# Layer-1 attention: softmax weights transposed as two 64-row tiles into two banks

### What is the reference?

```python
        g = NHEADS // KVHEADS
        k = jnp.repeat(k, g, axis=2)
        v = jnp.repeat(v, g, axis=2)
        scores = jnp.einsum('bqhd,bkhd->bhqk', q, k) / np.float32(np.sqrt(HEAD_DIM))
        causal = jnp.tril(jnp.ones((S, S), bool))
        scores = jnp.where(causal[None, None], scores, jnp.float32(-1e+30))
        attn = jax.nn.softmax(scores, -1)
        o = jnp.einsum('bhqk,bkhd->bqhd', attn, v).reshape(B, S, NHEADS * HEAD_DIM)
        x = x + o @ wo
```

### What does the change do?

Each 128x128 transpose becomes two, of the upper and of the lower 64 query rows, with a 64x64 identity; they write the banks of two rings' entries, one emptied by ScalarE (rows 0 to 63 of each head) and one by VectorE (rows 64 to 127). Key tiles are handled in pairs (0 and 1, then 2 and 3), so that a bank holds 64 queries x 4 heads x up to 2 key tiles. Both engines copy for each pair, into places of 64 columns in `tf`, and `times` waits for both. The layout of `tf` is as before.

```diff
-            def parts(g, part):
+            def pair(g, part):
                 nb = g // 2 % 4 + 1
-                return range(0, (nb + 1) // 2) if part == 0 else range((nb + 1) // 2, nb)
-
-            def taker(g, j):
-                return (act, dve)[place[g, j] % 2]
+                return tuple(range(2 * part, min(2 * part + 2, nb)))
+
+            def halves(p, js):
+                return p[:, 0:256 * len(js)].rearrange("p (k x q) -> p k x q", x=4, q=64)
+
+            def spots(g, js, u):
+                c = place[g, js[0]] % 12
+                return tf[:, c:c + len(js), :].rearrange("p k (x q) -> p k x q", x=4)[:, :, :, 64 * u:64 * u + 64]
...
                 def turn(g, part):
-                    for j in parts(g, part):
-                        who = taker(g, j)
-                        p, old = TX.take(who, ("tf", g, j))
-                        vacate(e, old)
-                        if j == 0:
+                    js = pair(g, part)
+                    if js:
+                        banks = []
+                        for u, who in enumerate((act, dve)):
+                            p, old = TX.take(who, ("tf", g, part, u))
+                            vacate(e, old)
+                            banks.append(p)
+                        if part == 0:
                             e.wait_ge(pool_.sem, pool_.at(("p", 2 * g + 1)))
-                        for f in range(2):
-                            for r in range(2):
-                                e.transpose(p[:, 256 * f + 128 * r:256 * f + 128 * r + 128],
-                                            ef[:, (2 * g + f) % 7, r, 128 * j:128 * j + 128], ident[:]
-                                            ).then_inc(pe.sem, pe.mark(("tf", g, j)))
+                        for k, j in enumerate(js):
+                            for f in range(2):
+                                for r in range(2):
+                                    at = 256 * k + 128 * f + 64 * r
+                                    for u in range(2):
+                                        q_ = slice(64 * u, 64 * u + 64)
+                                        e.transpose(banks[u][:, at:at + 64],
+                                                    ef[q_, (2 * g + f) % 7, r, 128 * j:128 * j + 128], ident[q_, q_]
+                                                    ).then_inc(pe.sem, pe.mark(("tf", g, part, u)))
                     pe.mark(("tr", g), 0)
 
                 def times(J):
...
-                    for g, j in ((2 * J + 1, i), (2 * J + 1, i - 1) if i else (2 * J, 0)):
-                        who = taker(g, j)
-                        e.wait_ge(who.sem, who.at(("tf", g, j)))
+                    for u, who in enumerate((act, dve)):
+                        e.wait_ge(who.sem, who.at(("tf", 2 * J + 1, i // 2, u)))
...
                 def turn(g, part):
-                    for j in parts(g, part):
-                        c = place[g, j]
-                        if taker(g, j) is act:
-                            if c >= 12:
-                                e.wait_ge(pe.sem, pe.at(("pv", tiles[c - 12][0] // 2)))
-                            e.wait_ge(pe.sem, pe.at(("tf", g, j)))
-                            e.activation(tf[:, c % 12, :], TX.of(("tf", g, j)), ACT.Copy
-                                         ).then_inc(act.sem, act.mark(("tf", g, j)))
+                    js = pair(g, part)
+                    if js:
+                        c = place[g, js[-1]]
+                        if c >= 12:
+                            e.wait_ge(pe.sem, pe.at(("pv", tiles[c - 12][0] // 2)))
+                        e.wait_ge(pe.sem, pe.at(("tf", g, part, 0)))
+                        e.activation(spots(g, js, 0), halves(TX.of(("tf", g, part, 0)), js), ACT.Copy
+                                     ).then_inc(act.sem, act.mark(("tf", g, part, 0)))
```

More of the change, by code:

```diff
@@ L2580, in turn @@
                 def turn(g, part):
[L2581 to L2587, removed]
+                    js = pair(g, part)
+                    if js:
+                        c = place[g, js[-1]]
+                        if c >= 12:
+                            e.wait_ge(pe.sem, pe.at(("pv", tiles[c - 12][0] // 2)))
+                        e.wait_ge(pe.sem, pe.at(("tf", g, part, 1)))
+                        e.tensor_copy(spots(g, js, 1), halves(TX.of(("tf", g, part, 1)), js)
+                                      ).then_inc(dve.sem, dve.mark(("tf", g, part, 1)))
                 def collect(J):
```

### What did one profiled run look like?

The page is one execution under the profiler, slowest core; times in us unless marked ns, Lnnn a source line. Parts: engine busy times, 40 slices in busy tenths (PEclk is TensorE's granted clock), DMA queues, the critical chain, the costliest instruction groups (busy, mean ns, idle before and its releaser), DMA issues.

```text
span 4817.8 us, 68819 instructions
## 1 busy us (share of the span) xinstructions
PE 4180.9 (87%) x22595; PEld 2504.9 (52%) x22595; DVE 3262.8 (68%) x9188; ACT 1926.9 (40%) x4463; POOL 1459.5 (30%) x1241
## 2 busy tenths in 40 slices
PE   5788888888888996998868899999999989969996
PEld 3444444444444543775534445554455545548885
DVE  7878788878787883567746586777767686643334
ACT  1253435343434443322225455555555555521211
POOL 0000000000000001334015564546555564635553
PEclk7899899899999998999989999999999999989998
DMA  5112121212211114872127421212111111138998
GB/s 116 23 29 43 23 42 27 38 27 40 39 31 27 31 16 139 264 211 78 44 74 100 71 59 34 61 34 59 46 46 54 44 56 40 47 95 234 236 237 238
DMA packets 322027, 380.04 MB, mean 79 GB/s; under 512 B 161126, under 2 KB 237182, under 8 KB 320542
## 3 DMA queue, kind: packets, MB, share of 16 engines
q1 hardware_dynamic: 275610, 301.62, 24.1%
q0 software_dynamic: 41952, 72.71, 8.3%
q10 hardware_dynamic: 4112, 1.32, 0.2%
HBM read 233.95 MB, written 94.77 MB: 68 GB/s over the span
## 4 chain that ended last, share of the span: by engine, by line
PE 60%; DVE 26%; DMA 5%; ACT 3%; issue 3%; SPq 2%; POOL 2%; DVEq 0%; ACTq 0%; POOLq 0%
DVE a_mm L1239 7%; PE PS L2245 6%; PE PS L2260 5%; PE PS L2273 5%; PE PS L2290 5%; PE PS L2756 4%; PE PS L2303 3%; PE PS L833 3%; DMA e_we<-in_exp 3%; PE PS L773 2%; PE PS L2765 2%; PE PS L1724 2%; PE PS L800 2%; DVE PS L2569 2%; PE PS L636 2%
## 5 line engine op out<-in xcount | busy, mean ns | idle before, releaser
L1239 DVE TENSOR_REDUCE a_mm<-PS 128x2 f32<-128x384 f32 (+4 forms) x1152 | 673.4, 610 | 237.4 <-PE PS L777 235.8
L970 ACT ACTIVATE a_PT<-PS 128x512 f32<-128x512 f32 x896 | 514.3, 602 | 631.1 <-PE PS L811 410.4
L2642 POOL TENSOR_TENSOR d_ef<-d_ef,d_zr 128x768 f32<-128x768 f32 (+3 forms) x512 | 641.0, 1261 | 394.8 <-DVE d_zr L2578 392.6
L2351 ACT ACTIVATE d_ef<-PS,d_nm 128x128 f32<-128x128 f32 (+3 forms) x1024 | 530.5, 525 | 404.3 <-DVE d_zr L2578 347.8
L2569 DVE CUSTOM_DVE_ANT_0 PS<-PS,d_cmask 128x128 f32<-128x128 f32 (+3 forms) x1024 | 482.0, 512 | 275.2 <-PE PS L2260 273.3
L1425 POOL DMA_INDIRECT list<-a_tok,slots x64 | 63.1, 985 | 1620.9 <-ACT a_PT L970 1414.2
L2260 PE MATMUL PS<-d_k,d_q 64*128 64x128 f32 (+3 forms) x2048 | 421.9, 490 | 79.3 <-ACT d_ef L2351 61.1
L773 PE MATMUL PS<-a_K,a_Q 96*128 96x192 bf16 (+4 forms) x2048 | 425.0, 286 | 67.0 <-DVE a_mm L1239 33.4
L2273 PE MATMUL PS<-ident,d_ef 128*128 128x128 f32 x2560 | 392.2, 290 | 33.6 <-POOL d_ef L2642 32.3
L2273 PEld LDWEIGHTS PS<-ident,d_ef 128*128 128x128 f32 x2560 | 282.9, 145 | 236.8 <-issue 100.6
L773 PEld LDWEIGHTS PS<-a_K,a_Q 80*128 80x128 bf16 (+1 forms) x2048 | 181.9, 104 | 379.0 <-DVE a_mm L1239 105.8
(11 more groups left out here) (378 smaller groups left out, 7689.3 us busy)
## 6 DMA issues: line engine op xcount, KB each, us to landing
e_we<-in_exp SPq DMA_DIRECT2D x79, 768.0 KB, 5.1
bc_big<-in_exp SPq DMA_DIRECT2D x96, 384.0 KB, 4.8
d_q<-d_rr SPq DMA_DIRECT2D x512, 64.0 KB, 2.0
e_xg<-xrow SPq DMA_DIRECT2D x79, 265.0 KB, 5.2
d_k<-d_rr SPq DMA_DIRECT2D x256, 64.0 KB, 2.0
a_Q<-scr SPq DMA_DIRECT2D x384, 32.0 KB
yrow<-bc_ob SPq DMA_DIRECT2D x48, 256.0 KB, 5.3
scr<-a_qsp SPq DMA_DIRECT2D x24, 384.0 KB, 3.0
```

The source lines that it names most:

```text
L970: e.activation(PT[:, 4 * (n % 2) + q4, :], RS.of(("exp", n, q4))[:, :], ACT.Exp, scale=S0).then_inc(act.sem, act.mark(("exp", n, q4)))
L1239: e.tensor_reduce(mm[:, i % 2, kind, c:c + len(gs)], RP.of(("top", b, u, kind, gs[0]))[:, 0:len(gs) * n].rearrange("p (g k) -> p g k", g=l ...
L2351: e.activation(ef[:, n % 7, r, 0:nk], S.of(("exp", n))[:, r, 0:nk], ACT.Exp, scale=-1.0, bias=nm[:, n % 7, r:r + 1], accum_out=zz[:, n % 7 ...
L2642: e.tensor_tensor(ef[:, n % 7, :, 0:nk], ef[:, n % 7, :, 0:nk], zr[:, n % 7, :].unsqueeze(2).to_broadcast([128, 2, nk]), ALU.mult).then_in ...
```

### What were the times without the change?

| | |
|---|---|
| time before, median of 3 (lowest to highest) | 4804.72 us (4803.37 to 4807.33) |
| span of the profiled execution | 4817.8 us |
| TensorE matmul busy | 4180.9 us, 87% |
| VectorE busy | 3262.8 us, 68% |
| ScalarE busy | 1926.9 us, 40% |
| GpSimd busy | 1459.5 us, 30% |
| transposes in `turn` (L2273), 2560 | 392.2 us of matmul time |
| ScalarE's copies to `tf` (L2362), 320 | 190.8 us, 596 ns each |

### What happened to the run time?

The kernel now needs 0.66% less time.

| | before | after |
|---|---|---|
| time, median (lowest to highest) | 4806.02 us (4803.37 to 4810.49) | 4778.67 us (4770.66 to 4781.8) |
| ratio, with 95% interval | | 0.9934 (0.9915 to 0.9953) |
| span of the profiled execution | 4817.8 us | 4777.0 us |
| TensorE matmul busy | 4180.9 us | 4051.8 us |
| attention stage, first scores to last output projection | 2495.0 to 4251.8, 1756.8 us | 2496.2 to 4210.4, 1714.2 us |

The change makes the kernel faster by 0.66%, 32 us by the ratio; the two medians lie 27 us apart. The two profiled executions lie 41 us apart, since that of before was one of its longer ones. All of the difference is inside the attention stage: outside it the two spans agree within 2 us.

The account below looks back on a forecast made before the run. The prediction took TensorE to bound the attention stage: about 125 us saved there (96, 20 and 10), of which 0.6, 75 us, reaches the end. It forecast 4730 us, range 4665 to 4805.

Parts of the forecast that it names:

- That the kernel gets faster, since TensorE sets most of the pace of the stage: Layer-1 attention stage: TensorE busy 377.72 of 400 us, so its saving mostly shortens the kernel; chance 0.78 of faster.
- That the two 64-row halves of a transpose run at once: Attention transposes: both row halves of the array overlap, a key tile falling from 0.43 to 0.28 us.
- That TensorE saves about 125 us: Attention transposes: 96 us on 640 key tiles, 20 on shorter last transposes, 10 on 64 groups that fall away.
- That 0.6 of the saving reaches the end, 75 us, with the bank waits counted in that factor: Attention stage: bank waits, evacuations, VectorE and the exp chain end more waits, so 0.6 of about 125 us is passed on.
- That each engine has 384 copies in place of 320, some half as wide: Evacuations of the transposes' banks: 384 an engine replace 320 of about 0.68 us on VectorE, counted against the saving.
- The other way out: Attention transposes: loads or issue serialize the halves, a key tile costs 0.5 us against 0.43, about 4845 us; slower, chance 0.14.

### Why was the prediction right in its mechanism and wrong in its sum?

**That the kernel gets faster, since TensorE sets most of the pace of the stage.** Right, though it is not alone: the kernel became 0.66% faster (0.47 to 0.85%). With half of the transposes left out of the kernel before, 0.60 of what TensorE saved reached the end; with VectorE's mask and maximum cut short in the same kernel, 178 us off VectorE gave 39 us.

**That the two 64-row halves of a transpose run at once.** Right. Sixteen transposes of 64 columns take 0.49 us, 0.031 each, where one after another at the measured rate would take 0.053. A key tile costs 0.24 us where 0.28 was forecast, and the 0.16 us that a group of transposes carried besides is gone from it.

**That TensorE saves about 125 us.** Right: its busy time fell by 129 us. Two errors of the sum cancelled in part here, which is luck. The transposes alone fell by 156 us, more than forecast; the values' matmuls and the output projection grew by 29, which the sum did not have. An output projection behind the transposes takes 1.92 us where it took 1.73, as one behind the 64-row score matmuls did already before: a full-array group pays for following a 64-row one.

**That 0.6 of the saving reaches the end, 75 us, with the bank waits counted in that factor.** This is the step that failed: the bank waits had no term of their own. The measured gain is 32 us, a quarter of the saving. The factor came from no row. It turned out to fit a saving on TensorE alone, which is a coincidence, since the forecast had the bank waits in it: with half of the transposes left out of the kernel before, and banks and copies untouched, TensorE was busy 121 us less and the kernel was 73 us faster, 0.60. What was missing is a term for the pairing, that is, for filling two banks together with two key tiles and emptying each with its own engine. With half the transposes left out and the key tiles also in such pairs, the same TensorE time (4059.3 against 4059.6 us) gave only 42 us. So pairing costs 31 us, give or take 12, of the 43 that are missing from the 75, and that is the main cause of the small gain. With whole transposes the pairing alone made the kernel 15 us slower, give or take 6. That it costs more when the transposes are short is likely but not clear of the scatter.

What the pairing does is seen in the trace. Before, the first of two banks could be copied while the second was still being filled, and a single key tile took one bank and one engine. Now all 16 transposes end before either copy starts, both engines copy in the same step, and a single key tile takes two of the three banks. TensorE's waits for these copies rose from 6.5 to 57 us; with the same TensorE saving and no pairs they were 12.5. A fourth trait is in the edit: of a group with two key tiles, the second used to be transposed one step later than the first, and now both are transposed in the earlier step. Which of the four weighs most was not separated. ScalarE's copies hold the change back: with them cut to a quarter (98 us less work) it was 23 us faster. Whether the same cut would have helped the kernel before is not known. Giving single key tiles back their one bank more than halved the waits for banks (52 to 22 us), while those for the exponential rose (65 to 93.5 us). That kernel was 11 us slower than the change, but it also gave up 25 us of TensorE's saving, so this says little on the bank alone.

The Trainium skill says in "TensorEngine Tiling (Array Packing)", under "Gotcha 1: PSUM Pressure", that different row tiles cannot access the same PSUM bank at once; by that the two halves need the two banks that the change gives them. No run here put both halves into one bank. The same page of the Trainium skill says under "PSUM Bottleneck" that tiling speeds up TensorE and not the evacuation of PSUM; the trace agrees, with copies of 0.60 and 0.68 us behind transposes of 0.49.

**That each engine has 384 copies in place of 320, some half as wide.** Right, and as work they cost almost nothing: ScalarE's busy time rose by 5 us and VectorE's by 0.3. The prediction gave neither them nor their timing a price.

**The other way out, that the halves would not overlap and the kernel would end at 4845 us.** It did not happen: the halves overlap. Of the 73 us that a saving of this size is worth, 31 are lost to the pairing. The remaining 10 may be scatter or a cost of the 64-row form; this stays open.

### What carries over to other kernels?

Price the saving and the new coupling apart. A factor for how much of an engine's saving arrives can be measured by leaving that much work out and touching nothing else; what the change then falls short of it is the cost of what else it brings. When a faster producer fills two buffers together and two engines empty them together, filling one no longer overlaps with emptying the other. Here a change of that kind, with all that came with it, cost 31 us of 73. And where engines wait for each other in a ring, a wait that disappears under one name may come back under another, so judge by the time and not by the sum of one row.

### What did the runs show of the hardware that was not expected?

- Float32 transposes of 64 rows by 64 columns on the two halves of the array ran at 0.031 us each in groups of 8 and 16, every one with its own weight load of 128 columns (143 ns each, 145 for 128 rows) and its own semaphore increment. A perfect halving of the old 0.107 us per 128 columns would be 0.027, so twice the instructions cost about 0.004 us each.
- Before, a group of full-array transposes behind 64-row score matmuls carried 0.16 us beside its streams, from end to end. With the 64-row ones that time is gone from the group (0.24 us for 8, 0.49 for 16), and 0.19 us appears in the next group if that one uses the full array: 1.92 against 1.73 us for the output projection, 3.63 against 3.44 for a projection.
- An engine that is 95% busy in a stretch was not the only limit: 121 us off TensorE gave 73 us, and 178 us off VectorE, 71% busy there (853.30 of the 1200 us from 2700 to 3900), gave 39 us in the same kernel.
